# A transformer block: GpSimd's waits, two orders of the second batch, and the last output

### Which function is being tuned?

```python
h = _layernorm(x, axis=-1) * (1 + ca) + sa
qkv = _rms(h) @ w_qkv.T
q, k, v = jnp.split(qkv, 3, axis=-1)
q = _rms(q)
k = _rms(k)
w = jnp.exp(k)
kv_cum = jnp.cumsum(w * v, axis=1)
w_cum = jnp.cumsum(w, axis=1)
y = jax.nn.sigmoid(q) * (kv_cum / (w_cum + 1e-06))
uv = y @ w_swiglu.T
u, g = jnp.split(uv, 2, axis=-1)
x = x + ga * (h + u * jax.nn.silu(g) @ w_out.T)
h = _layernorm(x, axis=-1) * (1 + cb) + sb
x = x + gb * (jax.nn.silu(h @ w_gate.T) * (h @ w_up.T)) @ w_down.T
```

### What was edited?

1. GpSimd: six waits in the second batch's turn are taken out (on `h_done` twice, `h2_done`, `ww_sum`, `wwlo_ready`, `y_ready`); none of them guards data that GpSimd reads or writes next.
2. ScalarE: one of the squares of batch 1's second tile goes ahead of y's high part, and batch 1's exponential goes ahead of the first tanh of batch 0. The small scaling of the mean square (`rms_prep`) of batch 2 moves from VectorE to ScalarE.
3. VectorE: batch 2's layer norm is cut in two halves, and y's low part of batch 1 goes between them.
4. The last output: VectorE multiplies the first half by the gate, into `x_again`, and GpSimd adds; VectorE does both for the second half. SyncE issues the first half's store and ScalarE the second's.

```diff
@@ sync
-            for t in range(TPB):
-                sp.wait_ge(out_half, t + 1)
-                sp.dma_start(out_bat[B[0]][:, t, :], x1[:, B[2], t, :]).then_inc(out_stored[B[2]], 16)
+            sp.wait_ge(out_half, 1)
+            sp.dma_start(out_bat[B[0]][:, 0, :], x1[:, B[2], 0, :]).then_inc(out_stored[B[2]], 16)
@@ gpsimd
             low(s_step(0, 3), 3)
-            pool.wait_ge(h_done, TPB * 3)
             b = 1
             split(15, 16, 17)
             low(s_step(b, 0), 0)
             rms_scale(at(2))
             ln2_scale(0)
-            pool.wait_ge(h2_done, TPB)
             low(s_step(b, 1), 1)
             ln1_scale(3)
             qk_scale(2)
-            pool.wait_ge(h_done, TPB * 4)
             split(18)
-            pool.wait_ge(ww_sum, 3)
             low(s_step(b, 2), 2)
             split(19)
-            pool.wait_ge(wwlo_ready, 3)
             split(20)
             low(s_step(b, 3), 3)
             split(21, 22)
             low(g_step(0, 0), 0)
             split(23)
-            pool.wait_ge(y_ready, 3)
             low(g_step(0, 1), 1)
...
+            pool.wait_ge(gd_half, 1)
+            o = x1[:, b % 2, 0, :]
+            pool.tensor_tensor(o, x_again[:, 0, :], o, ALU.add).then_inc(out_half, 1)
@@ scalar
             qk_part(at(1), 0, 0)
             split(7)
+            qk_squares(at(1), 1, 1, (0,))
             yT_hi_first()
             v_out_part(at(1), 0, 0)
-            qk_part(at(1), 1, 1)
+            qk_squares(at(1), 1, 1, (1,))
+            qk_out_part(at(1), 1, 1)
             v_out_part(at(1), 1, 1)
             split(8)
+            exp_part(at(1))
             tanh_s(0, 0)
-            exp_part(at(1))
             split(9)
...
             yT_hi_part(at(1))
             h_squares(at(2))
+            rms_prep(at(2))
...
+            B = at(b)
+            se.wait_ge(out_last, 1)
+            se.dma_start(out_bat[b][:, 1, :], x1[:, B[2], 1, :]).then_inc(out_stored[B[2]], 16)
@@ vector
             y_part(at(1))
-            ln1_h(at(2))
+            ln1_scaled(at(2))
             yT_lo_part(at(1))
+            ln1_shifted(at(2))
             b = 1
             x1_part(at(0), acc_d)
             gated_s(b, 0)
             hT_lo_part(at(2))
-            rms_prep(at(2))
...
-            for t, acc in enumerate((acc_d, acc_o)):
-                ve.wait_ge(d_half, t + 1)
-                o = x1[:, b % 2, t, :]
-                ve.scalar_tensor_tensor(out=acc[:, half(0)], in0=acc[:, half(0)], scalar=1.0, in1=gb_out[:, :],
-                                        op0=ALU.mult, op1=ALU.mult).then_inc(gd_half, 1)
-                ve.wait_ge(gd_half, t + 1)
-                ve.tensor_tensor(o, acc[:, half(0)], o, ALU.add).then_inc(out_half, 1)
+            ve.wait_ge(d_half, 1)
+            ve.wait_ge(x1_ready, NBATCH)
+            ve.scalar_tensor_tensor(out=x_again[:, 0, :], in0=acc_d[:, half(0)], scalar=1.0, in1=gb_out[:, :],
+                                    op0=ALU.mult, op1=ALU.mult).then_inc(gd_half, 1)
+            ve.wait_ge(d_half, 2)
+            ve.scalar_tensor_tensor(out=acc_o[:, half(0)], in0=acc_o[:, half(0)], scalar=1.0, in1=gb_out[:, :],
+                                    op0=ALU.mult, op1=ALU.mult).then_inc(gd_half, 1)
+            ve.wait_ge(gd_half, 2)
+            o = x1[:, b % 2, 1, :]
+            ve.tensor_tensor(o, acc_o[:, half(0)], o, ALU.add).then_inc(out_last, 1)
```

More of the change, by code:

```diff
@@ L305, in adaln_kernel @@
         out_half = sem("out_half")
+        out_last = sem("out_last")
         def by_feat(b):
@@ L827, in ww_hi_first, with rms_prep @@
                     se.activation(ww_parts[t][0], tok[:, 0, t, D:3 * D], ACT.Copy).then_inc(ready, 1)
[L829 to L833, removed]
+            def rms_prep(B):
+                b, p = B[0], B[2]
+                se.wait_ge(hsq_ready, TPB * (b + 1))
+                se.activation(ms[:, p, :], hsq[:, p, :], ACT.Copy, scale=1.0 / D, bias=EPS_RMS).then_inc(ms_ready, 1)
+                se.wait_ge(ms_ready, b + 1)
                 for s, f in enumerate((4 * EPS_RMS, EPS_RMS)):
-                    se.activation(ems[:, 1, :, s], ms[:, 1, :], ACT.Copy, scale=f).then_inc(ems_ready, 1)
+                    se.activation(ems[:, p, :, s], ms[:, p, :], ACT.Copy, scale=f).then_inc(ems_ready, 1)
             def yT_hi_first():
@@ L944, in _ @@
             kv_first()
-            rms_prep_second()
+            rms_prep(at(1))
             rows_part(1)
@@ L1090, in ln1_stats, with ln1_scaled @@
                 ln1_var(B)
-            def ln1_h(B, rows=None):
+            def ln1_scaled(B, rows=None):
                 b = B[0]
@@ L1103, in ln1_h, with ln1_shifted @@
                                             in1=rows[:, D:2 * D], op0=ALU.subtract, op1=ALU.mult).then_inc(h_part, 1)
+            def ln1_shifted(B, rows=rows1):
+                b = B[0]
+                h = hx[:, B[4], :, :]
                 ve.wait_ge(rstd1_ready, b + 1)
@@ L1110, in ln1_h @@
                                             in1=rows[:, 0:D], op0=ALU.mult, op1=ALU.add).then_inc(h_done, 1)
+            def ln1_h(B, rows=None):
+                ln1_scaled(B, rows)
+                ln1_shifted(B, rows1 if rows is None else rows)
             def blocks(blk, src, ready):
```

### Where does the old version spend its time?

One profiled execution on the slowest core, in us unless ns is written; L12 is line 12 of the kernel. 1 busy time (PEld: TensorE's weight loads), 2 busy tenths in 40 slices (PEclk: granted clock), 3 DMA queues, 4 the chain that ended last, 5 costly groups with the idle time before them and its releaser, 6 DMA issues.

```text
span 645.8 us, 14256 instructions
## 1 busy us (share of the span) xinstructions
PE 638.3 (99%) x5117; PEld 620.0 (96%) x5117; DVE 529.4 (82%) x944; ACT 297.1 (46%) x684; POOL 305.5 (47%) x263
## 2 busy tenths in 40 slices
PE   9999999999999999999999999999999999999997
PEld 6789999999999999999999999999999999999997
DVE  6798889788788888879788788888879888587465
ACT  6766644353534535354353534435354353533222
POOL 5685854444445444354454444444445444434320
PEclk9999999999999999999999999999999999999999
DMA  8454023242312424132242313324132142213100
GB/s 324 158 153 132 2 66 99 74 123 69 86 57 70 111 73 119 37 87 73 73 122 73 92 46 73 106 73 122 38 99 57 57 106 57 61 31 73 43 24 19
DMA packets 48703, 54.26 MB, mean 84 GB/s; under 512 B 5568, under 2 KB 29952, under 8 KB 48672
## 3 DMA queue, kind: packets, MB, share of 16 engines
q1 hardware_dynamic: 48672, 53.88, 29.1%
HBM read 39.34 MB, written 14.52 MB: 83 GB/s over the span
## 4 chain that ended last, share of the span: by engine, by line
PE 92%; DVE 4%; POOL 2%; issue 1%; ACT 1%; DVEq 0%; ACTq 0%; POOLq 0%
PE bank L1494 17%; PE bank L1495 17%; PE bank L1496 17%; PE bank L1519 9%; PE bank L1520 9%; PE bank L1521 9%; PE bank L1597 3%; PE bank L1599 3%; PE bank L1598 3%; POOL a_lo L551 1%; PE bank L1714 1%; PE bank L1709 1%; PE bank L1719 1%; PE bank L1628 1%; POOL w_lo L345 1%
## 5 line engine op out<-in xcount | busy, mean ns | idle before, releaser
L551 POOL TENSOR_TENSOR a_lo<-act,a_hi 128x512 fp32r<-128x512 f32 x123 | 165.0, 1342 | 230.4 <-ACT a_hi L725 226.6
L725 ACT ACTIVATE a_hi<-act 128x512 fp32r<-128x512 f32 x127 | 80.1, 631 | 214.5 <-DVE act L1055 214.5
L1494 PE MATMUL bank<-yT_hi,w_hi 128*128 128x256 f32 x512 | 143.7, 281 | 1.5 <-DVE yT_lo L1195 1.1
L1495 PE MATMUL bank<-h2T_lo,w_hi 128*128 128x256 f32 x512 | 143.4, 280 | 0.0
L1496 PE MATMUL bank<-h2T_hi,w_lo 128*128 128x256 f32 x512 | 143.1, 280 | 0.0
L1494 PE MATMUL bank<-h2T_hi,w_hi 128*128 128x256 f32 x512 | 143.0, 279 | 0.0
L1495 PE MATMUL bank<-yT_lo,w_hi 128*128 128x256 f32 x512 | 143.0, 279 | 0.0
L1496 PE MATMUL bank<-yT_hi,w_lo 128*128 128x256 f32 x512 | 142.8, 279 | 0.0
L1519 PE MATMUL bank<-w_hi,a_hi 128*128 128x256 f32 x496 | 139.4, 281 | 0.3 <-POOL a_lo L551 0.2
L1520 PE MATMUL bank<-w_lo,a_hi 128*128 128x256 f32 x496 | 139.5, 281 | 0.0
L1521 PE MATMUL bank<-w_hi,a_lo 128*128 128x256 f32 x496 | 139.4, 281 | 0.0
(11 more groups left out here) (161 smaller groups left out, 1078.7 us busy)
## 6 DMA issues: line engine op xcount, KB each, us to landing
rows<-mod_rows SPq DMA_DIRECT2D x30, 256.0 KB, 3.8
stage<-weights SPq DMA_DIRECT2D x27, 256.0 KB, 5.0
h_blocks_dram<-stage SPq DMA_DIRECT2D x104, 64.0 KB, 1.9
stage<-h_blocks_dram SPq DMA_DIRECT2D x26, 256.0 KB, 3.2
hx<-x SPq DMA_DIRECT2D x16, 256.0 KB, 4.0
x_again<-x SPq DMA_DIRECT2D x16, 256.0 KB, 3.8
out<-x SPq DMA_DIRECT2D x15, 256.0 KB, 2.1
y_blocks_dram<-stage SPq DMA_DIRECT2D x52, 64.0 KB, 1.8
```

The costliest lines, as they stand in the source:

```text
L551: pool.tensor_tensor(a_lo[:, s, :], act[:, s % NACT, :], a_hi[:, s, :].bitcast(F32), ALU.subtract).then_inc(alo_ready, 1)
L725: se.activation(a_hi[:, s, :], act[:, s % NACT, :], ACT.Copy).then_inc(ahi_ready, 1)
L1494: pe.matmul(out, w_hi[:, c:c + P], hi, start=k == 0, stop=False)
L1495: pe.matmul(out, w_hi[:, c:c + P], lo, start=False, stop=False)
```

### How long did it take before?

| | before |
|---|---|
| median time of 3 runs | 647.92 us (647.79 to 648.69) |
| profiled execution's own time | 647.52 us |
| its span | 645.8 us |
| PE busy | 638.3 us (99%) |
| DVE busy | 529.4 us (82%) |
| ACT busy | 297.1 us (46%) |
| POOL busy | 305.5 us (47%) |
| chain that ended last, PE's share | 92% |
| granted TensorE clock | full, mean 1.0 |
| a 128x256 product on GpSimd (L584) | 0.74 us |

### What happened to the run time?

The edit hardly moved the run time (+0.18%).

The changed kernel takes 649.38 us (median of 15 runs, 648.84 to 649.96) against 647.97 us (647.72 to 648.79) for the kernel before, run beside it. The ratio of the runs is 1.0018 with a 95% interval of 1.0011 to 1.0025. So it is slower: by 1.2 us by the ratio, by 1.4 us by the medians. I had forecast 646.7 us and a range that ended at 647.6.

The account below looks back on a forecast made before the run. TensorE was taken to bound the kernel, busy 638.3 of 645.8 us. Gains of 0.6 + 0.2 + 0.4 + 0.2 less 0.2 for collisions gave 1.2 us, so 646.7 us, range 646.0 to 647.6.

Parts of the forecast that it names:

- The step that failed: Batch 2's `rms_prep` leaving VectorE, where TensorE has no wait: claimed to be worth nothing by itself.
- The collision of GpSimd with VectorE: Batch 1, GpSimd's waits removed: about 0.65 us lost per pair that meets, mostly absorbed by TensorE's slack; 0.2 us taken off.
- The 0.6 us ahead of the running sum of batch 1: TensorE's wait for `ww_lo`: should go, as ScalarE's chain loses a 0.39 us square and overtakes a 0.60 us tanh.
- The 0.2 us for `a_lo`: TensorE's wait for GpSimd's `a_lo`: should go too, as VectorE and GpSimd move along behind the earlier chain.
- The 0.4 us ahead of batch 1's first step: TensorE's wait put down to issue: should go, as `yT_lo` no longer waits for the layer norm's second half, 0.87 us.
- The tail: After the last matmul: first half's addition on GpSimd lets VectorE's second half start some 0.2 us sooner.
- The rival that I named: GpSimd meets five or so VectorE operations before batch 2's `ww_lo`; TensorE waits some 3 us; 649.7 us; slower: chance 0.09.

### Why was the prediction wrong?

**The main cause of the outcome** is the place of ScalarE's loop in its list of instructions. The change put four more instructions ahead of it (152 before, 156 after, in the built program); three of them are the small scaling that it moved from VectorE, the fourth is a semaphore wait that comes with the new order. With 156, instructions are fetched again around each of the loop's two jumps back: 25 packets in the smaller of the two instruction queues (q14) against 15, all ten of the difference between 218 and 546 us. ScalarE stands idle for about 2.2 us each time. ScalarE is only 46% busy, but right behind the jump it makes the squares from which a serial chain leads to `ww_lo`, and TensorE waits for that. The two jumps cost TensorE 0.67 and 0.76 us, 1.43 us in all. Four empty instructions put ahead of the same loop in the kernel before gave a ratio of 1.0021 (1.0012 to 1.0030), with medians of 649.73 and 648.20 us, and with the same 25 packets and stalls. Taking the scaling off ScalarE again (153 instructions) brought the changed kernel from a ratio of 1.0018 to 0.9996.

The Trainium skill has this mechanism in "Runtime: NRT & Kernel Launch", section "Instruction fetch mechanics": instructions stream through a small memory of two blocks, and a taken branch whose target has left that window "forces a DMA fetch of the target page before execution can continue". The traces agree in kind: of the changed kernel's ten added packets, one runs inside the 2.54 us in which ScalarE stands at its first jump back. The Trainium skill gives blocks of 16 KiB there; q14's packets are 0.20 MB / 25 = 8 KB. No run here shows how many instructions the window holds.

**The step that failed** is the sentence that moving the scaling from VectorE to ScalarE is "worth nothing by itself". I costed the operations (some 0.2 us each, on an idle engine, where TensorE has no wait) and not the length of the list ahead of a loop. In its place the runs showed a loss of 1.4 us: with the scaling back on VectorE the changed kernel's ratio fell by 0.0022.

**The collision of GpSimd with VectorE** was named, but its size and its place were wrong. I took off 0.2 us in all and relied on slack, since TensorE has no gap in batch 1. But the first of the removed waits, on batch 2's layer norm, had kept GpSimd off the second pass of the layer norm's first half. That half took 2.56 us and not 1.53, it now stands directly ahead of `yT_lo`, and TensorE does wait there: 0.6 us ahead of batch 1's first step, where it was 0.4 us. Putting that one wait back brought the changed kernel from a ratio of 1.0018 to 1.0005, 0.8 us; by the traces, the stretch from batch 1's running sum to its first step went from 13.74 to 12.97 us. The other five waits stayed out in the fastest kernel here; what each of them is worth alone was not tried. The Trainium skill's page "SBUF — State Buffer", section "Who interferes with whom", says that a VectorE instruction with two inputs in SBUF contends with a GpSimd one that reads SBUF, and that one with at most one SBUF input, outside the two-port modes, doesn't. The trace agrees: the layer norm pass reads `hx` and `rows`, both in SBUF, and was slowed; `yT_lo`, which reads one of its two inputs from PSUM, took 0.68 us beside the same splits.

**The 0.6 us ahead of the running sum of batch 1** should have gone, by a square of 0.39 us and a tanh of 0.60 us taken out of the chain. The wait went from 0.58 to 0.28 us. Counted from the first matmul on batch 0's `hT`, the exponential starts 0.63 us sooner, and not 0.99 us, as it now waits 0.17 us for its scale from GpSimd. `ww_lo` starts only 0.37 us sooner, as VectorE's product behind the exponential ran beside a weight split of GpSimd (1.31 us, it was 1.06). The running sum itself starts 0.36 us sooner: 22.39 us after that matmul in the kernel before, and 22.03 us after it in the changed one. I added two durations as if nothing else stood close behind them.

**The 0.2 us for `a_lo`** should have gone along, and stayed. GpSimd's `a_lo` moved up together with TensorE: it starts 44.02 - 33.98 = 10.04 us after batch 1's running sum in the kernel before, and 44.71 - 34.68 = 10.03 us after it in the changed kernel.

**The 0.4 us ahead of batch 1's first step** should have gone by y's low part overtaking half of the layer norm. With the collision it grew to 0.6 us; with the one wait put back it was gone. So that step held once the collision was out of the way.

**The tail** was forecast to lose 0.2 us. From the start of the last matmul to the end of the span it took 645.80 - 642.24 = 3.56 us before and 647.89 - 644.42 = 3.47 us after. VectorE's last operation did end about 0.16 us sooner after that matmul (1.21 us against 1.37 us), but the stretch from there to the end, in which the last store is issued and lands, grew from 2.20 to 2.26 us.

**The sum.** I had 0.6 + 0.2 + 0.4 + 0.2 - 0.2 = 1.2 us of gain. With the scaling back on VectorE and that one wait back in GpSimd's list the kernel ran at a ratio of 0.9987, 0.8 us faster: 647.20 us. The parts close: 1.4 us lost by the scaling and 0.8 us by the wait, less 0.8 us gained by the rest, is 1.4 us, against a measured 1.2 us by the ratio and 1.4 us by the medians. The rival that I named, a chain of collisions up to batch 2's `ww_lo` costing 3 us, didn't happen, though its 649.7 us lies near the measured 649.38 us; that is chance. From batch 1's running sum to batch 2's it took 32.97 us, against 32.87 us before, and only the one collision ahead of `yT_lo` reached TensorE.

### What carries over to other kernels?

Count a change's instructions ahead of a loop on each engine, and not only their time: compare the instruction packets of the page's queue rows before and after, and look for an idle time put down to issue at the loop's first instruction. If it has appeared, move a few instructions to another engine, which removed it here. And before a wait of GpSimd is removed as needless for the data, look at which VectorE operation with both inputs in SBUF it had kept apart, and whether that operation leads to TensorE.

### What was not expected of the hardware?

- Between 153 and 156 instructions ahead of ScalarE's loop of 250, q14's packets of 8 KB go from 15 to 25 and each jump back costs ScalarE an idle time of 2.02 to 2.22 us. Where in between the edge lies, and why it lies there, was not tried. VectorE's loop of 375 instructions, with 192 to 195 ahead of it, showed no idle time of this kind.
- The start of the kernel, up to the first matmul on `hT`, varied between 11.59 and 12.73 us from profile to profile, in part with the same code. That is nearly as much as this change moved the time, so two single profiles must be compared stretch by stretch, not by their spans.
